# Layer 3's mixture of experts: computing each expert on the tokens of its list

**Trace summary.** How to read it: one execution, slowest core, us unless ns; L and a number is a source line. 1 busy time by engine, 2 the same in 40 slices (tenths; PEclk the granted TensorE clock), 3 DMA queues, 4 the chain that set the end, 5 groups by cost and what they waited for, 6 DMA issues and landing times. The chain is left out here.

```text
span 2994.2 us, 64621 instructions
## 1 busy us (share of the span) xinstructions
PE 2474.0 (83%) x21337; PEld 1411.3 (47%) x21338; DVE 1874.6 (63%) x3715; ACT 1384.3 (46%) x2505; POOL 480.0 (16%) x749
## 2 busy tenths in 40 slices
PE   4599999999949995499677599999948982658996
PEld 2133333333336773266454455555525652425774
DVE  4799999999952334588625777777753336733223
ACT  2388888888813334511232377777722321102222
POOL 1222222222200000044200022222222030300000
PEclk8699999999979997699798999999969996758998
DMA  2211111111120000000050000000041110000000
GB/s 71 76 33 34 34 33 33 34 33 32 34 65 0 0 0 7 0 1 0 9 170 29 11 20 21 18 18 18 18 129 35 37 42 8 11 18 0 0 0 28
DMA packets 75128, 86.79 MB, mean 29 GB/s; under 512 B 8898, under 2 KB 49326, under 8 KB 74798
## 3 DMA queue, kind: packets, MB, share of 16 engines
q1 hardware_dynamic: 73006, 81.67, 9.3%
q0 software_dynamic: 2048, 4.20, 0.5%
HBM read 59.37 MB, written 18.09 MB: 26 GB/s over the span
## 5 line engine op out<-in xcount | busy, mean ns | idle before, releaser
L868 DVE TENSOR_REDUCE l0h_negmax<-l0h_s 128x1 f32<-128x1024 f32 x528 | 633.7, 1222 | 53.4 <-PE l0h_s L785 26.1
L855 ACT ACTIVATE l0h_pT<-l0h_s 128x512 f32<-128x512 f32 x1024 | 556.0, 594 | 167.3 <-PE l0h_s L793 167.2
L2132 DVE TENSOR_REDUCE l2a_negmax<-l2a_sc 128x1 f32<-128x1024 f32 x256 | 310.0, 1216 | 134.9 <-PE l2a_sc L2034 134.9
L2112 ACT ACTIVATE l2a_pT<-l2a_sc,l2a_negmax 128x1024 f32<-128x1024 f32 x256 | 285.7, 1116 | 111.8 <-DVE l2a_negmax L2132 111.8
L793 PE MATMUL l0h_s<-l0h_qs,l0h_ks 112*32 112x512 bf16 x4096 | 336.3, 389 | 0.0
L804 PE MATMUL l0h_mix<-l0h_pT,l0h_vs 128*32 128x256 f32 x4096 | 312.0, 381 | 0.0
L2034 PE MATMUL l2a_sc<-l2a_qT,l2a_kT 64*128 64x512 f32 x512 | 254.4, 615 | 1.8 <-issue 1.8
L2034 PE MATMUL l2a_sc<-l2a_qT,l2a_kX 64*128 64x512 f32 x512 | 252.6, 615 | 0.0
L785 PE MATMUL l0h_s<-l0h_ks,l0h_qs 32*128 32x512 bf16 x1056 | 208.8, 393 | 25.9 <-DMA l0h_qs<-l_query_parts 18.7
L431 DVE SCALAR_TENSOR_TENSOR x_tok<-l3fex_res,l3f_comb,x_tok 128x128 f32 x256 | 72.1, 345 | 182.6 <-PE l3fex_res L380 177.9
L747 POOL TENSOR_TENSOR l0h_qs<-l0h_diag,l0h_mcut 16x1024 bf16<-16x1024 bf16 x65 | 138.3, 2128 | 293.9 <-DVE l0h_mcut L878 288.4
(11 more groups left out here) (636 smaller groups left out, 3942.7 us busy)
## 6 DMA issues: line engine op xcount, KB each, us to landing
l0h_qs<-l_query_parts SPq DMA_DIRECT2D x402, 32.0 KB
l2a_kX<-l2a_kT SPq DMA_DIRECT2D x64, 128.0 KB, 2.3
l0h_ks<-l_key_parts SPq DMA_DIRECT2D x268, 16.0 KB
l0h_ks<-l_key_parts SPq DMA_DIRECT2D x134, 32.0 KB
l1f_w<-in_L_ffn_e_W SPq DMA_DIRECT2D x1, 4096.0 KB
l1f_wg<-in_L_ffn_e_Wg SPq DMA_DIRECT2D x1, 4096.0 KB
l_query_parts<-l0p_parts SPq DMA_DIRECT2D x8, 384.0 KB, 2.5
l_key_parts<-l0p_parts SPq DMA_DIRECT2D x8, 384.0 KB, 2.4
```

Source lines behind the costliest of these rows:

```text
L855: nc.scalar.activation(pT[:, t % TR, o * GW:(o + 1) * GW], s2[:, o], ACT.Exp, scale=INV).then_inc(exp_done, 1)
L868: nc.vector.tensor_reduce(negmax[:, q, 0, t:t + 1], s1[:, t % 2], AX.X, ALU.max, negate=True).then_inc(max_done, 1)
L2112: nc.scalar.activation(pT[:, kt % RING], sc[:, slot], ACT.Exp, bias=negmax[:, slot:slot + 1], accum_out=total[:, kt % RING:kt % RING + 1]) ...
L2132: nc.vector.tensor_reduce(negmax[:, slot:slot + 1], sc[:, slot], AX.X, ALU.max, negate=True).then_inc(max_done, 1)
```

**Old kernel.**

| what | us |
|---|---|
| median of three runs | 2999.46 |
| the profiled execution | 2995.95 |
| span of the profiled execution | 2994.2 |
| TensorE matmul busy | 2474.0 (83%) |
| VectorE busy | 1874.6 (63%) |
| ScalarE busy | 1384.3 (46%) |
| GpSimd busy | 480.0 (16%) |
| mean granted TensorE clock, share of full | 0.909 |
| store of the result (2,048 KB), issue to landing | 8.7 |
| experts of layer 3, first instruction to the layer norm | 2713.5 to 2969.5 |
| first pass of the last layer norm (32 statistics) | 6.3 |

**Task.**

```python
n_tok = b * s                      # 4096
k = n_tok // E                     # 512
xf = x.reshape(n_tok, h)
Sm = jax.nn.softmax(xf @ Wr + br, axis=-1)
G_t, idx_t = jax.lax.top_k(Sm.T, k)
G, idx = G_t.T, idx_t.T
tokens = xf[idx]
group = jnp.arange(E) // GS        # GS = 2
mid = silu(jnp.einsum('keh,ehf->kef', tokens, W_up[group]) + b_up[group])
out = jnp.einsum('kef,efh->keh', mid, W_down) + b_down
y = jnp.zeros_like(xf).at[idx].add(G[..., None] * out)
# then x = layernorm(x + y)
```

**Patch.** The router adds its bias on VectorE, while it copies the logits out of PSUM, and no longer by a second matmul of each group. `x_tok` is stored to two DRAM arrays: `x_rows` (rows of 128 values and 8 weights) and `y_sum`. `top_tokens` gives a 0/1 mask `hot`. `token_lists` makes the list of each expert's tokens: running counts give each chosen token its slot, one-hot factors of the slot's low 4 and high 5 bits are multiplied on TensorE with the token's number, and the table goes through DRAM into `listed`. `listed_experts` gathers 4 x 128 rows per expert by indirect DMA, transposes them, computes the expert on these 512 tokens, scales by the weight and adds the rows to `y_sum` by an accumulating indirect DMA. When all have been added, `y_sum` is read back to `x_tok` in eight pieces, and the last layer norm waits for each.

```diff
 def layernorm(...)
+                    if arrived and t % TG == 0:
+                        dve.wait_ge(arrived[t // TG], 16)
 ...
-        w, b = c.sb("w", [P, CT]), c.sb("b", [1, CT])
+        w, b = c.sb("w", [P, CT]), c.sb("b", [P, 1])
+        b_loaded = c.sem("b_loaded")
-                sp.wait_ge(padded, 2)
+                sp.wait_ge(padded, 1)
-                    sp.dma_start(b[:, 0:E], bias_dram).then_inc(w_loaded, 16)
+                    sp.dma_start(b[:], bias_dram).then_inc(b_loaded, 16)
-                pe.wait_ge(w_loaded, 16 if bias_dram is None else 32)
+                pe.wait_ge(w_loaded, 16)
-                        ins = nc.tensor.matmul(out, w[:], keep.x_T[:, g * GW:(g + 1) * GW], start=True, stop=bias_dram is None)
-                        if bias_dram is not None:
-                            ins = nc.tensor.matmul(out, b[:], keep.ones[0:1], start=False, stop=True)
+                        ins = nc.tensor.matmul(out, w[:], keep.x_T[:, g * GW:(g + 1) * GW], start=True, stop=True)
-                nc.vector.memset(b[:], 0.0).then_inc(padded, 1)
+                if bias_dram is not None:
+                    dve.wait_ge(b_loaded, 16)
-                    nc.vector.tensor_copy(byexp[:, s], acc[:, s]).then_inc(copied, 1)
+                    if bias_dram is None:
+                        nc.vector.tensor_copy(byexp[:, s], acc[:, s]).then_inc(copied, 1)
+                    else:
+                        nc.vector.tensor_scalar(byexp[:, s], acc[:, s], b[:], None, ALU.add).then_inc(copied, 1)
...
 def top_tokens(...)
-def top_tokens(nc, keep, tag, probs, comb, count):
+def top_tokens(nc, keep, tag, probs, hot, count):
-                ch.step(nc.vector.tensor_tensor(ge[:], ge[:], eq[:], ALU.add))
-                nc.vector.tensor_tensor(val[:], val[:], ge[:], ALU.mult).then_inc(moved, 1)
+                nc.vector.tensor_tensor(ge[:], ge[:], eq[:], ALU.add).then_inc(moved, 1)
-                        comb[:].rearrange("p (q r e) -> p r e q", r=TP, e=8)[:, r],
+                        hot[:].rearrange("p (q r e) -> p r e q", r=TP, e=8)[:, r],
-                    ins = nc.tensor.transpose(turned[:, 2 + r, 0:P], val[:, r * P:(r + 1) * P], keep.ident[:])
+                    ins = nc.tensor.transpose(turned[:, 2 + r, 0:P], ge[:, r * P:(r + 1) * P], keep.ident[:])
...
+def token_lists(nc, keep, tag, probs, hot, listed, list_dram, rows_out, weights_out):
...
+        with nc.Block() as block:
+            @block.gpsimd
+            def _(pool):
+                kw = dict(base=0, allow_small_or_imprecise_dtypes=True)
+                ch = Chain(pool, made)
+                ch.step(nc.gpsimd.iota(lows[:], pattern=[[1, LO]], channel_multiplier=0, **kw))
+                ch.step(nc.gpsimd.iota(highs[:], pattern=[[HI, E], [1, HI]], channel_multiplier=0, **kw))
+                ch.step(nc.gpsimd.iota(tile_no[:], pattern=[[1, NT]], channel_multiplier=0, **kw))
+                ch.step(nc.gpsimd.iota(token_no[:], pattern=[[1, 1]], channel_multiplier=1, **kw))
+                ch.step(nc.gpsimd.memset(own[:], 1.0))
+                ch.step(nc.gpsimd.affine_select(out=own[:], in_=own[:], compare_op=ALU.is_ge, fill=0.0, base=0,
+                                                pattern=[[-LO, E]], channel_multiplier=1))
+                ch.step(nc.gpsimd.affine_select(out=own[:], in_=own[:], compare_op=ALU.is_ge, fill=0.0, base=LO - 1,
+                                                pattern=[[LO, E]], channel_multiplier=-1))
+            @block.tensor
+            def _(pe):
+                nc.tensor.matmul(before[:, 1, 0:NT * E], keep.ones[:, 0:P], hot[:], start=True, stop=True)
+                nc.tensor.matmul(before[:, 0, 0:NT * E], keep.upto[:], hot[:], start=True, stop=True).then_inc(counted, 1)
+                flat = lambda x, t: x[:, t].rearrange("p e k -> p (e k)")
+                pe.wait_ge(token_ready, 1)
+                pe.wait_ge(high_ready, 1)
+                for t in range(NT):
+                    ins = nc.tensor.matmul(found[:, 0, 0:E * HI], flat(by_token, t), flat(is_high, t), start=(t == 0), stop=(t == NT - 1))
+                ins.then_inc(token_found, 1)
+                pe.wait_ge(tile_ready, 1)
+                for t in range(NT):
+                    ins = nc.tensor.matmul(found[:, 1, 0:E * HI], flat(by_tile, t), flat(is_high, t), start=(t == 0), stop=(t == NT - 1))
+                ins.then_inc(tile_found, 1)
+            @block.scalar
+            def _(act):
+                act.wait_ge(made, 4)
+                act.wait_ge(low_ready, 1)
+                whole = lambda x: x[:].rearrange("p t e k -> p (t e k)")
+                nc.scalar.activation(whole(by_token), whole(is_low), ACT.Copy, scale=token_no[:]).then_inc(token_ready, 1)
+            @block.vector
+            def _(dve):
+                ch = Chain(dve, chain_sem)
+                nc.vector.memset(zeros[:], 0.0).then_inc(chain_sem, 1)
+                ch.count += 1
+                nc.vector.tensor_tensor(comb[:], probs[:], hot[:], ALU.mult).then_inc(weighed, 1)
+                dve.wait_ge(counted, 1)
+                ch.step(nc.vector.tensor_copy(tot[:], before[:, 1, 0:NT * E].rearrange("p (t e) -> p e t", e=E)))
+                ch.step(nc.vector.tensor_tensor_scan(cum[:].rearrange("p e t -> p (e t)"), tot[:].rearrange("p e t -> p (e t)"),
+                                                     zeros[:], zeros[:, 0:1], ALU.add, ALU.add))
+                ch.step(nc.vector.tensor_tensor(cum[:], cum[:], tot[:], ALU.subtract))
+                ch.step(nc.vector.tensor_tensor(three(row), before[:, 0, 0:NT * E].rearrange("p (t e) -> p t e", e=E),
+                                                by_expert(cum), ALU.add))
+                ch.step(nc.vector.tensor_tensor(row[:], row[:], hot[:], ALU.mult))
+                ch.step(nc.vector.tensor_scalar(slot[:], row[:], -1.0, None, ALU.add))
+                ch.step(nc.vector.tensor_scalar(low_i[:], slot[:], LO - 1, None, ALU.bitwise_and))
+                nc.vector.tensor_scalar(high_i[:], slot[:], 4, None, ALU.arith_shift_right).then_inc(chain_sem, 1)
+                ch.count += 1
+                ch.step(nc.vector.tensor_copy(low[:], low_i[:]))
+                nc.vector.tensor_copy(high[:], high_i[:]).then_inc(chain_sem, 1)
+                ch.count += 1
+                dve.wait_ge(made, 3)
+                spread = lambda x, k: x[:].rearrange("p (t e) -> p t e", e=E).unsqueeze(3).to_broadcast([P, NT, E, k])
+                nc.vector.tensor_tensor(is_low[:], lows[:].unsqueeze(1).unsqueeze(1).to_broadcast([P, NT, E, LO]), spread(low, LO),
+                                        ALU.is_equal).then_inc(low_ready, 1)
+                dve.wait_ge(chain_sem, ch.count)
+                nc.vector.tensor_tensor(is_high[:], highs[:].unsqueeze(1).to_broadcast([P, NT, E, HI]), spread(high, HI),
+                                        ALU.is_equal).then_inc(high_ready, 1)
+                dve.wait_ge(low_ready, 1)
+                merged = lambda x: x[:].rearrange("p t e k -> p t (e k)")
+                nc.vector.tensor_tensor(merged(by_tile), merged(is_low), tile_no[:].unsqueeze(2).to_broadcast([P, NT, E * LO]),
+                                        ALU.mult).then_inc(tile_ready, 1)
+                dve.wait_ge(made, 7)
+                owned = own[:].unsqueeze(2).to_broadcast([P, E, HI])
+                out = lambda v: found[:, v, 0:E * HI].rearrange("p (e h) -> p e h", h=HI)
+                for v, ready in ((0, token_found), (1, tile_found)):
+                    dve.wait_ge(ready, 1)
+                    ch.step(nc.vector.tensor_tensor(mine[:, v], out(v), owned, ALU.mult))
+                    ch.step(nc.vector.tensor_reduce(sums[:, v], mine[:, v].rearrange("p e h -> p h e"), AX.X, ALU.add))
+                nc.vector.scalar_tensor_tensor(out=table[:], in0=sums[:, 1], scalar=float(P), in1=sums[:, 0],
+                                               op0=ALU.mult, op1=ALU.add).then_inc(table_ready, 1)
+            @block.sync
+            def _(sp):
+                sp.wait_ge(weighed, 1)
+                sp.dma_start(rows_out, three(comb)).then_inc(weights_out, 16)
+                sp.wait_ge(table_ready, 1)
+                sp.dma_start(list_dram.rearrange("(p h) -> p h", h=HI), table[:]).then_inc(written, 16)
+                sp.wait_ge(written, 16)
+                per = COUNT // P
+                with nc.allow_non_contiguous_dma(reason="runs of four indices"):
+                    sp.dma_start(listed[:].rearrange("p (e k) -> p e k", k=per),
+                                 list_dram.rearrange("(e p k) -> p e k", p=P, k=per)).then_inc(fetched, 16)
+                sp.wait_ge(fetched, 16)
+                sp.wait_ge(weights_out, 16)
+def listed_experts(nc, keep, tag, listed, x_rows, y_sum, weights_in, loads, x_out, rows, up, b_up, down, arrived):
+    E, RING, ROW = 8, 3, D + 8
+    nf, per = len(rows), TG
+    RAW = 4
+    with ExitStack() as st:
```

(165 more changed lines are left out.)

**Effect.** The kernel now needs 4.2% less time.

Over four runs beside four of the kernel before, the kernel after takes 2874.98 us (2873.11 to 2876.27) and the kernel before 3000.12 us (2995.33 to 3003.55). The ratio is 0.9584, with a 95% interval of 0.9571 to 0.9597: 125 us less.

The account below looks back on a forecast made before the run. TensorE bounded the old experts, GpSimd's DMA issuing the new. Experts and statistics 256 + 6 = 262 us become 105 + 43 = 148 us with the lists; with the router's 15 us, 129 us less: 2870 us, between 2848 and 2905.

Parts of the forecast that it names:

- The main cause: Layer 3's experts: TensorE is the limit, busy 236.3 of 239.5 us; of 32 rises and 64 falls, 8 each are left.
- GpSimd becomes the limit of the experts: Listed experts: GpSimd's indirect DMAs need 10 us per expert, against some 7 us of TensorE work at the full clock.
- 64 indirect DMAs at 1.25 us, 80 us: Listed experts: GpSimd issues 64 gathers and scatters, priced from layer 2 scatters starting 1.27 us apart; 80 us.
- The way to the other side: Accumulating scatters, shown by no row, each add 4 us to GpSimd's chain: about 3000 us; slower given 0.02.
- Start, landing and reading back, 25 us: Around the experts: first gather and expert about 12 us, last landing 3, reading back 8.7, plus a last statistics piece.
- The lists, 43 us: Between search and experts, added in series: comparisons, short steps, 64 matmuls, start and first product, table; 43 us.
- The comparisons and short steps: In the lists on VectorE: 8,192 and 4,096 element comparisons 13 us, ten short steps 5 us.
- The 64 products: In the lists on TensorE: 64 matmuls at the half clock, 0.25 us each from half a transpose, 16 us.
- Writing and fetching the table: In the lists: the table's way out to DRAM and back, 5 us.
- The router, 15 us for eight bias products: Layer 3's router: it loses eight bias products of 1.9 us, on its path; 15 us less.
- a unit of the old experts: Old expert stage: 32 units of 512 tokens by two experts, read as 7.6 us each.
- their first instruction: Old expert stage: its start was read as 2713.5 us, giving 256 us until 2969.5.

**Why the prediction was right, and where a step of it missed.**

The kernel was forecast at 2870 us, from 2848 to 2905, and takes 2875.0. The main cause is the one that was named. Layer 3's experts made every expert's result for all 4,096 tokens, with TensorE busy 236 of 239.5 us; now each expert works on its 512 tokens, and the stretch from the search to the end of the last statistics is 157.5 us long, lists and reading back included, where it was 263.3. With the router of before put back, so that only the lists and the listed experts are new, the kernel still takes 2894.3 us: by the traces, from the router's start on, these parts bring 104 of the 122 us.

**GpSimd becomes the limit of the experts: right.** With every down-projection computed twice, TensorE was busy 16.7 us longer (at a granted clock of 0.85 instead of 0.75), the stretch in which GpSimd issues grew by 2.9 us, and the kernel took 2876.9 us instead of 2875.0. Had TensorE still set the time, those 16.7 us would have shown in it.

**64 indirect DMAs at 1.25 us, 80 us: the term that was too small.** The rows behind it were of plain scatters of layer 2. It holds for the 32 gathers; the 32 accumulating scatters start 1.86 us apart, so the issuing takes 99.5 us. That the adding does it was shown by leaving it out: the issue fell from 1.56 to 0.96 us, the landing from 3.3 to 2.2 us, and the kernel to 2855.6 us. The way to the other side that the prediction named, an unpriced accumulating scatter, was thus real, with 0.6 us each in place of the 4 it needed. An accumulating scatter also went out in 144 packets and a plain one in 32; whether that makes the issue longer is not shown. For such an issue the Trainium skill (Perfetto Trace Analysis, "DMA Instruction — SWDGE (GPSIMD)") says that what the profile shows ends when the descriptors are made, and not when the data has moved; the trace agrees, with 1.56 us of issue and the landing 3.3 us after the issue began. The Trainium skill (DMA: Bandwidth & Descriptors, "Anatomy of one DMA — SWDGE (gpsimd) path") calls the making of descriptors small and puts most of a DMA's fixed cost into its completion. Here the measurement decides otherwise: the issue was 1.56 of the 3.3 us of an accumulating scatter, and of the 64 in a row the issuing took 99.5 us, while their landings showed as 4.9 us of waiting and 1.9 us after the last.

**Start, landing and reading back, 25 us: about right in sum.** GpSimd waited 8.8 us in all (3.9 for the first expert, and 4.9 for landings of scatters, which the term did not have), landing and reading back took 7.5 us until the layer norm began, and the statistics then took their full 6.3 us, because the norm's block opened only after the eighth load had been issued. In this term and the one before, 105 us were forecast and 122.7 came.

**The lists, 43 us: too large.** They take 34.8 us. The comparisons and short steps were priced right (17.3 us for 18). The 64 products took 9.6 us instead of 16, for two reasons. The price of 0.25 us each, taken from transposes at half clock, was too high: the first 32 took 0.19 us each at a mean clock of 0.58. And the next 32 took 0.11 us each at the full clock, which TensorE had been granted by then. Writing and fetching the table took 4 us instead of 5.

**The router, 15 us for eight bias products: right size by luck, wrong mechanism.** The prediction took away the bias products' own time and left everything else as it was. The block got 15.8 us shorter, but as the difference of two things that were not foreseen. First, TensorE's part fell by 24.8 us, from 28.4 to 3.6, because the products with the tokens, which use four column groups of TensorE, now run side by side. The kernel before itself shows this: its layer 0 and layer 2 routers, which have no bias, run their 16 passes in under 4 us. Put alone into the kernel before, the changed router made the block 22.3 us shorter. With the bias products kept and only moved behind the others, the same 32 passes took 7.5 us. The Trainium skill (TensorEngine Tiling (Array Packing), "Key Properties") says that a change of tiling mode, and not just of tile, drains TensorE, and that different tiles can work in parallel. The trace of the kernel before fits this: a product began only as the bias product before it ended, although it used another column group. No run has the change of rows without a shared column group, so it is not tested. Second, 9 us of the 24.8 were given back, because the router's block ended only when SyncE had issued the weight loads (2.4 us) and the two stores of `x_tok` (6.7 us). With the stores issued in the search block instead, the block took 10.5 us and the kernel 2866.3.

Two readings of the stretch before were slightly off and moved nothing: a unit of the old experts takes 7.8 us at the full clock and not 7.6, and their first instruction is at 2713.1 us and not 2713.5.

So the forecast came within 5 us in part by luck, because errors met: 18 us too little for the experts and what follows them, 8 too much for the lists, and a router whose two surprises cancelled. The sum said 129 us less; the profiles show 121, the medians 125. The 4 us between those two are within the spread of the kernel before, whose profiled execution (2995.95 us) was among its fastest.

What stays open: why executions differ by up to 9 us ahead of layer 3's router, what in an accumulating scatter makes its issue longer, and a direct test of what keeps products and bias products by turns from running side by side.

**What to carry to other kernels.**

When sparse work replaces dense work, price the engine that issues the gathers and scatters, each kind of DMA by a row of its own kind; here an accumulating scatter held GpSimd for 1.86 us from start to start and a plain one for 1.25. A small product of another shape between products that could run side by side can cost more than its own passes: here removing the bias products gave 24.8 us on TensorE, and ordering by shape alone gave 20.9. Put long DMA issues into a block in which their engine has time: here a block ended only when SyncE had issued its stores, though nobody needed the data yet, and moving them gave 7.0 us.

**What the runs showed of the hardware.**

- On TensorE, 32 passes of 32 columns by 512 (half of them with 128 rows, half with 1 row) took 28.4 us with product and bias product by turns and 7.5 us with them grouped in fours, at a granted clock of 0.52 and 0.50.
- An indirect scatter of 128 rows of 512 bytes takes GpSimd 0.96 us to issue when it overwrites and 1.56 us when it adds; it lands 2.2 and 3.3 us after the issue began and goes out in 32 and 144 packets.
- One store of 2 MB from 128 partitions, right behind another one, held SyncE for 6.3 us (5.6 us when moved into the search), where the store ahead of it took 0.4 us.
